# One decoder layer on one core: the order of ScalarE's work in the attention loop, values weighed in pairs, and a third buffer of transposed probabilities

**Trace summary.** How to read it: one execution, slowest core, us unless ns; L and a number is a source line. 1 busy time by engine, 2 the same in 40 slices (tenths; PEclk the granted TensorE clock), 3 DMA queues, 4 the chain that set the end, 5 groups by cost and what they waited for, 6 DMA issues and landing times.

```text
span 330.3 us, 6009 instructions
## 1 busy us (share of the span) xinstructions
PE 265.0 (80%) x1959; PEld 201.5 (61%) x1959; DVE 287.3 (87%) x492; ACT 249.7 (76%) x467; POOL 206.3 (62%) x142
## 2 busy tenths in 40 slices
PE   7999977788877776667777776799899999889990
PEld 6544456566656665555565555586465566589980
DVE  1787879999999999999999999988969988882574
ACT  2569999999998989899999999963587768422341
POOL 7510519999999999898988989957000000570244
PEclk9999979999999999999999999999999999979996
DMA  7996311232423143323231320000000000016000
GB/s 159 299 303 195 129 64 62 67 128 65 128 66 127 63 130 125 99 95 108 84 128 64 127 66 0 4 0 1 2 0 2 2 0 3 18 40 154 9 31 27
DMA packets 15362, 26.25 MB, mean 79 GB/s; under 512 B 1955, under 2 KB 8892, under 8 KB 15332
## 3 DMA queue, kind: packets, MB, share of 16 engines
q1 hardware_dynamic: 14564, 24.76, 24.3%
q0 software_dynamic: 768, 1.11, 1.1%
HBM read 23.49 MB, written 2.51 MB: 79 GB/s over the span
## 4 chain that ended last, share of the span: by engine, by line
PE 35%; DVE 24%; POOL 16%; issue 15%; ACT 6%; DMA 1%; DVEq 1%; POOLq 0%; SPq 0%; ACTq 0%
DVE arena L1338 18%; POOL arena L462 14%; PE bank L788 13%; PE bank L832 4%; DVE acc L1348 3%; PE bank L1040 3%; PE bank L1198 3%; PE bank L1206 3%; ACT arena L720 2%; PE bank L854 2%; PE bank L1059 2%; ACT arena L691 2%; PE bank L820 2%; DMA cw<-in_L_attn_convb_w 1%; PE bank L983 1%
## 5 line engine op out<-in xcount | busy, mean ns | idle before, releaser
L462 POOL TENSOR_TENSOR arena<-arena,k_maskT 128x1024 f32<-128x1024 f32 x64 | 150.7, 2400 | 34.9 <-DVE arena L1325 19.5
L1338 DVE TENSOR_TENSOR_SCAN arena<-bank,arena 128x512 f32<-128x512 f32 x128 | 147.1, 1224 | 0.8 <-issue 0.8
L788 PE MATMUL bank<-ident,arena 128*128 128x128 f32 x714 | 105.1, 282 | 50.1 <-DVE arena L1338 44.3
L788 PEld LDWEIGHTS bank<-ident,arena 128*128 128x128 f32 x714 | 76.7, 141 | 84.3 <-DVE arena L1338 57.9
L583 ACT ACTIVATE bank<-delta,a_neg 128x508 f32<-128x508 f32 x128 | 88.3, 692 | 6.6 <-DVE arena L1338 5.8
L629 ACT ACTIVATE conv_in_T<-bank,c_col 128x256 f32<-128x256 f32 x192 | 80.4, 473 | 8.4 <-PE bank L788 7.7
L940 PE MATMUL bank<-ident,conv_in_T 128*128 128x128 f32 x384 | 52.5, 273 | 0.0
L940 PEld LDWEIGHTS bank<-ident,conv_in_T 128*128 128x128 f32 x384 | 44.2, 141 | 0.6
L474 POOL TENSOR_SCALAR rstd<-moments 128x2 f32<-128x2 f32 (+3 forms) x5 | 1.2, 247 | 53.4 <-DVE moments L1394 53.4
L1348 DVE SCALAR_TENSOR_TENSOR acc<-bank,c_col,acc 128x256 f32<-128x256 f32 x64 | 28.0, 490 | 0.0
L691 ACT ACTIVATE arena<-bank 128x1024 f32<-128x1024 f32 x16 | 16.4, 1024 | 13.2 <-PE bank L788 13.2
(11 more groups left out here) (181 smaller groups left out, 323.2 us busy)
## 6 DMA issues: line engine op xcount, KB each, us to landing
k_maskT<-b_rows SPq DMA_DIRECT2D x32, 512.0 KB, 3.7
w_sb<-in_L_ffn_w SPq DMA_DIRECT2D x1, 2048.0 KB, 9.9
dispatched_tokens<-zeros SPq DMA_DIRECT2D x1, 650.0 KB, 18.0
x_tok<-in_x SPq DMA_DIRECT2D x1, 512.0 KB, 4.4
ctx_tok<-in_ctx SPq DMA_DIRECT2D x1, 512.0 KB, 4.4
out<-uT SPq DMA_DIRECT2D x1, 512.0 KB, 4.4
arena<-dispatched_tokens SPq DMA_DIRECT2D x1, 260.0 KB, 3.4
early_weights<-in_L_attn_in_proj_w SPq DMA_DIRECT2D x1, 256.0 KB, 5.2
```

The costliest lines, as they stand in the source:

```text
L462: gp.tensor_tensor(dBx[g % 2][h], du[:, dr, h, :], b_bc[:, g % RING, :], ALU.mult).then_inc(dBx_ok, 1)
L788: return pe.transpose(dst, src, ident[0:src.shape[0], 0:src.shape[0]])
L1338: ve.tensor_tensor_scan(o, a, v, 0.0, ALU.mult, ALU.add).then_inc(scanned, 1)
```

**Starting point.**

| what | value |
|---|---|
| time, median of 3 runs | 333.13 us (332.05 to 333.16) |
| the profiled execution's own time | 332.31 us |
| its span | 330.3 us |
| busy share of the span | PE 80%, VectorE 87%, ScalarE 76%, GpSimd 62% |
| 260 to 270 us, inside the attention loop | PE 9.90 of 10 us busy, VectorE 9.18, ScalarE 7.76, granted clock 1.00 |
| PE idle until an exponential, before the transposes at 234.39, 237.64 and 277.85 us | 1.09, 0.52 and 0.72 us |
| the exponential (L720), the copy of transposed probabilities (L691) | 16 each; mean 1140 and 1024 ns |

**Computes.**

```python
Q = query @ Wq.T; K = key @ Wk.T; V = value @ Wv.T
scores = jnp.einsum('bqhd,bkhd->bhqk', Qh, Kh) / jnp.sqrt(HEAD_DIM)
attn = jax.nn.softmax(scores, axis=-1)
out = jnp.einsum('bhqk,bkhd->bqhd', attn, Vh).reshape(b, s, 128)
return out @ Wo.T
```

**Patch.** ScalarE's loop now does the exponential of step i first and the copy of step i - 1's transposed probabilities behind it; the copies of the last residual ("rT", "C") and the last queries ("qC") stand behind these. TensorE weighs both halves of a batch in one place, at the odd step, where it used to weigh one half in each step. The transposed probabilities have three SBUF buffers for two, and a semaphore that told of the first half's products goes away.

```diff
-        probT = [arena[:, 3 + c, :].rearrange("p (h k) -> p h k", h=CH) for c in range(2)]
+        probT = [arena[:, 3 + c, :].rearrange("p (h k) -> p h k", h=CH) for c in range(3)]
...
-        av_half = sem("av_half")
...
-            if i % 2 == 0 and i >= 2:
+            if i % 2 == 1 and i >= 3:
                 plan += [(f"av{i // 2 - 1}", 6)]
...
             def copy_probs(c):
 
                 to_read(sc, f"pT{c}")
-                if c >= 2:
-                    if c % 2:
-                        to_read(sc, f"av{c // 2 - 1}")
-                    else:
-                        sc.wait_ge(av_half, c // 2)
-                was_read(f"pT{c}", sc.activation(probT[c % 2].rearrange("p h k -> p (h k)"),
+                if c >= 3:
+                    to_read(sc, f"av{(c - 3) // 2}")
+                was_read(f"pT{c}", sc.activation(probT[c % 3].rearrange("p h k -> p (h k)"),
...
             for i in range(2 * B):
-                if i == 5:
-                    copy_queries("C")
                 if i == 2 * B - 1:
                     evacuate("raw0", rawT[:, half(0)])
-                if i >= 1:
-                    copy_probs(i - 1)
-                if i == 4:
-                    copy_part("rT", "C", res1T)
                 if i == 0:
                     copy_part("rT", "B", res1T)
...
                 sc.activation(prob[i % 3], prob[i % 3], ACT.Exp, scale=rstd[:, i // 2:i // 2 + 1]).then_inc(exp_ok, 1)
                 if i == 0:
                     copy_queries("B")
+                if i >= 1:
+                    copy_probs(i - 1)
+                if i == 4:
+                    copy_part("rT", "C", res1T)
+                if i == 5:
+                    copy_queries("C")
...
-                                     probT[c][:, h % CH, :], start=True, stop=True)
-                if not c:
-                    last.then_inc(av_half, 1)
-                else:
+                                     probT[i % 3][:, h % CH, :], start=True, stop=True)
+                if c:
                     filled(f"av{b}", last)
...
-                if i >= 2:
+                if i % 2 == 1 and i >= 3:
+                    weigh_values(i - 3)
                     weigh_values(i - 2)
```

**After the run.** Slower: a run takes 0.92% more time than it did.

The kernel became slower: 335.42 us (median of 4 runs, 335.06 to 335.84) against 332.62 us for the kernel before (4 runs, at 332.05, 332.10, 333.13 and 333.16); ratio 1.0092, 95% interval 1.008 to 1.0103. The ratios leave out one slow execution (344.33 us, in the first experiment) and are not the quotients of the medians beside them. The profiled execution's span grew from 330.3 to 333.5 us.

A forecast was written before the change was run, and what follows sets the result against it. The prediction took TensorE and VectorE as both nearly full in the attention loop, ScalarE not the limit. It added 1.0 + 0.8 + 0.6 = 2.4 us to 333.13, giving 335.5 us, range 332.6 to 337.2.

The forecast's parts named there:

- the query copy: Attention loop, fifth half: the last queries' copy, behind exponential and probabilities' copy, delays VectorE's reciprocal by about 1.0 us.
- the ring: Steady pairs: reciprocal, maximum, subtraction, exponential, copy, transposes, turned values close a loop; five pairs cost 0.5 to 1.0 us.
- the pairing: Last round: weighing both halves together puts one product of 0.64 us ahead of the last transposes, costing 0.6 us.
- TensorE was nearly full: Attention loop's steady part: TensorE waits only about 0.17 us per pair of halves, for the exponential.
- The other side: Attention loop: earlier exponential removes TensorE's waits, late query copy and ring hide; 330.1 us; over 0.5% faster given 0.10.
- The third buffer: Transposed probabilities in SBUF: the added buffer removes no wait that the prediction could see; no size in the sum.

The follow-up runs named there:

- the first experiment: The changed kernel with only the copy of the last queries put back at the head of step 5, before that step's exponential: 333.63 us, ratio 1.0034.

**Why the prediction was right, and where its sizes were off.**

The prediction was 335.5 us, slower by 2.4 us; measured were 335.42 us and 2.80 us. That 335.5 lies so near 335.42 is partly luck: it was counted from 333.13 us, and the kernel before was 332.62 us, the middle of four executions in two groups about 1 us apart; the sum was too small by about as much. In the two traces the loop's end slips by 3.09 us, within the ratio's interval (2.7 to 3.4 us). The three terms were 1.0 for the query copy, 0.8 for a ring of waits and 0.6 for the pairing of the products; they measured 1.14, 1.51 and 0.44 us.

**The main cause is ScalarE's new order, and the largest part of it the place of one short copy.** With the new order and the third buffer alone, the products weighed by single halves as before, the kernel took 335.10 us, a ratio to the kernel before of 1.0072; the whole change made 1.0092. In the trace the pairing's share of the 3.09 us is 0.45. The order acts at two places.

- *The query copy.* It was predicted that the copy of the last four batches' queries, moved behind the copy of the fifth half batch's transposed probabilities, would hold PSUM bank 7, and that VectorE's first reciprocal, which needs the values turned into that bank, would come about 1.0 us later, an earlier start of 0.5 us already taken off. The reciprocal came at 248.08 for 247.04 us (1.14 us later with the traces' offset of 0.10 added), and the fifth transposes about 0.64 us sooner. The queries were done at 244.85 us, ScalarE stood idle for 0.70 us until the transposes ended at about 245.7, and the query copy ran at 246.68 us, behind the copy that waited for them. The Trainium skill's page "PSUM — Partial Sum Buffer", section "Engine vs sequencer instructions", says that ScalarE's queue is strictly first in, first out. The trace agrees: a copy whose input was ready stood behind one that waited. With that one line put back alone the reciprocal came at 246.36 us and the kernel took 333.63 us, a ratio of 1.0034 for 1.0092.
- *The ring.* It was predicted that the copy of transposed probabilities, now behind the exponential, closes a ring (reciprocal, maximum, subtraction, exponential, copy, transposes, turned values) that costs 0.1 to 0.2 us in each of five pairs, a pair being the two steps of a batch. The chain of waits of the changed kernel shows that ring, and the pair went from 6.49 to 6.75 us; with the new order and single halves it was 6.74 us. With the turned values put ahead of the transposes, which takes those out of the ring, the pair fell to 5.94 us and the kernel to 332.21 us (ratio 0.9991).

**The term that was mis-sized is the ring**: 0.5 to 1.0 us was said, 0.8 in the sum, and 1.5 us was measured (first to last reciprocal: 32.49 us before, 34.00 after). Exponential and copy together took 2.06 us, the lower of the two values that the sum gave them. But it took the transposes as starting when the copy ends, and 0.14 us pass between; five times that is 0.7 us, which is what was missing. (The subtraction's end was put at 262.92 us, where its row gives 262.94; that changes nothing.)

**The pairing** was priced at 0.6 us, once, in the last round, as the 0.64 us that a row gives one group of 16 products. 32 products together hold the last transposes back for 1.01 us where 16 did for 0.57, so 0.44 is the size; with single halves put back the last transposes came 0.45 us earlier. What the prediction did not see is that the pairing is a cost in every pair too, hidden here behind the ring: with ScalarE's old order and the pairing kept, the pair took 6.88 us and the kernel 335.31 us (ratio 1.0079). So either part of the change makes most of the loss by itself, each for its own reason, and the two do not add up. Once the products are paired and the query copy stands at its old place, the new order is even the better one: 1.0034, against 1.0079 with the old.

**That TensorE was nearly full**, waiting 0.17 us in a pair, holds for the kernel before: from the scores to the transposes 1.23 us passed, and 1.06 us where nothing was waited for. But the prediction did not ask what the pairing does to TensorE's own work. Paired, the pieces ran in 5.94 us when nothing held them up, 0.38 less than the 6.32 us before without the wait, and that gain was lost in waits of 0.77 us and more for the copy. These sizes are distances between starts. The Trainium skill's page "Perfetto Trace Analysis", section "Tensor Engine Instruction (MATMUL, LD_WEIGHTS)", says that the profiler estimates the end of such an instruction. The trace fits that: a group of twelve transposes is given 1.53 us, and the products behind it start 1.46 us after its start.

**The other side**, the case for a faster kernel, counted on the removal of TensorE's waits for the exponential. Early they shrank, from 1.09 to 0.62 and from 0.52 to 0.27 us, and the third transposes began 1.33 us sooner; but near the end the wait grew from 0.72 to 1.47 us, and in the pairs from 0.17 to 0.77 us. All of these are now for the copy. By the fifth half 0.64 us of the early gain was left. VectorE, which was busy without a gap until that half's subtraction, set when its exponential could run, and the queries, which stand ahead of its transposes on TensorE, waited 0.80 us for the copy of the last residual, moved like the query copy; no run put that copy back alone. Then the query copy turned the gain into a loss of 1.14 us. **The third buffer** was said to remove no wait: in the kernel before, the idle time ahead of all 16 copies was ended by the transposes (13.2 us in all) and never by the products whose buffer they need. It was not tried alone; with it in place one order of the work ran at a ratio of 0.9991.

**What to carry to other kernels.**

An engine that is not the bottleneck still hands out buffers and banks: before moving a short copy behind a longer operation, list who waits for the bank that it reads, and put the copies that release others first. When work is reordered in a pipeline, follow the ring that comes back to the same instruction one round later; its length is a floor under the round, whatever each engine's busy share is. Grouping two pieces on an in-order engine can shorten its own work, here by 0.38 us in 6.32, and still cost time: it matters in which gap they stood. And a part of a change that loses by itself may win beside another part, so each is tried with and without the others.

**What the runs showed of the hardware.**

- From the end of ScalarE's copy out of PSUM to the start of the transposes that waited for it, 0.14 us passed in each of the pairs shown by the chain of waits; from the end of the exponential to the transposes that waited for it, 0.04 us. The transposes carry two waits, the exponential's first and the copy's second. The order of the waits fits more rows than the kind of work: behind ScalarE's copies of 128x512 out of PSUM, TensorE started 0.14 us later where that wait was the second (the first turned values of the changed kernel, at 247.42 us) and 0.04 us later where it was the first (the last turned values of the kernel before, at 284.83 us). Turning the two waits round was not tried.
- ScalarE's copies took 1.00 us right behind an exponential and 1.02 us behind an idle moment. An exponential behind a copy started 0.92 us after the copy's start, and a copy behind an exponential of 1.15 us started 1.05 us after its start: neighbours on ScalarE overlap by about 0.1 us in either order.
- 16 products of 128x32 weights with 128 columns held TensorE's next group back for 0.57 us, 32 in one group for 1.01 us, in the steady pairs.
